# Three blocks of a macaron layer on eight cores: from three programs with barriers and timed stages to one program with a written order on each engine

## The chip, the cores and the metric

The kernel runs on the 8 NeuronCores of one Trainium2 chip. All cores run the same program on their own data: two cores share one of the four sequences, each giving the output for one part of it, and no core waits for another. The metric is the device time in microseconds of the slowest core, the median of several runs.

On a core five engines work side by side, each through its own list of instructions in order: TensorE (PE: matmuls and transposes, with the weight loads PEld beside them), VectorE (DVE), ScalarE (ACT), GpSimd (POOL) and SyncE (SP), which here issues all transfers. They meet at semaphores only: an instruction waits until a counter has reached a value.

## The reference

Per sequence `x` of 1024 tokens by 256, in float32, with `ffn` the same function and weights both times:

```python
x = x + 0.5 * ffn(layernorm(x))
x = x + attn(layernorm(x))
x = x + 0.5 * ffn(layernorm(x))
```

`ffn` is two layers, each of local attention and a feed-forward part:

```python
def _layer(x, wqkv, qs, ksc, wo, lg, lb, w1, b1, w2, b2):
    h = shift_token(x)              # upper half of the columns comes from the token before
    q, k, v = jnp.split(h @ wqkv, 3, axis=-1)      # 8 heads of 64
    q = l2norm(q) * qs; k = l2norm(k) * ksc
    q, k = rotary_xpos(q, k)
    o = local_attention(q, k, v)    # windows of 128, each with the window before it
    x = x + o @ wo
    h = layernorm(shift_token(x)) * lg + lb
    a, g = jnp.split(h @ w1 + b1, 2, axis=-1)      # 2 x 682 columns
    return x + (a * gelu(g)) @ w2 + b2
```

`attn` is causal attention with 16 heads of 16 over the whole sequence, with an rms norm and rotary tables on q and k. A core computes 5 of the 8 tiles of 128 tokens in the end; the tiles before them are its halo and are computed too where later stages need them.

## The kernel before

The work goes by tiles of 128 tokens. The program is three calls in a row: `local_block` ("ffn1", 2 layers of 8 tiles: 16 tiles), `attention_block` ("attn", 4 pairs of tiles, of which pairs 1 to 3 have queries) and `local_block` again ("ffn2", 6 tiles in the first layer, the first of them for its keys alone, and 5 in the second: 11 tiles). Names that begin with `ffn_` or `attn_` in the rows are those of the two functions. Each call takes its own buffers, loads what it needs from DRAM and leaves `x` in DRAM (`x_cur`, `x_res`); then `between_iterations` (L105) has all engines wait for each other, clears the semaphores and has them wait again.

Most products are split in two float32r parts, `hi` and `lo`, and take three matmuls (L636 to L638; L1501 to L1503). ACT writes `hi`, DVE `lo`.

The stages of a local tile, with the engine that has the long part of it: H transposes `x_tok` and `x_shift` (PE L644; ACT and DVE split it); A1 makes q, k and v (PE, 3 banks of 512 columns), ACT squares, DVE sums the squares and multiplies by the rotary tables (L997 to L1012), POOL adds both halves (L1143), AN takes the inverse root (POOL L1151) and scales q and k (POOL L1156), writing every head twice, side by side, into `ffn_qk_twice`; A2 transposes those on PE (L644, 16 of 128x128 a tile), so that both halves of the partitions hold the head. S and M find a maximum for each query from rough scores (PE L665, DVE L1029), C makes the scores (PE L687 to L690) and their exponentials (ACT L875), PV and D1, D2 the output of the attention. E1, EN and E2 are the layer norm (`ffn_hn`, DVE L1060 and L1071, ACT L901). FA, FB and F2 are the feed-forward part, for two tiles at a time (the last product reads `ffn_actT_hi` and `ffn_actT_lo`, POOL L1180).

In the attention block, rough scores for the maxima (PE L1537, DVE L1853, 160 of them), the scores (PE L1520, with masks L1524 and L1529), the exponentials (ACT L1697) and the sum over the values (PE L1553) take most of the time.

What sets the order: `whole_plan` gives every stage of every tile a time, the tile's "turn" plus the stage's offset from `SCHEDULES`, sorts all by it, and every engine walks the same plan and does its own part of each stage. An engine that comes to a stage whose input is late waits, and what stands behind it waits too. PSUM has 8 banks; a local block has 4 work banks that are used in turn, one for rough scores, two for scores, one for outputs.

SP issues transfers in the plan's order as well: weights in pieces through three slots of `ffn_staged`, the rotary tables (RT, a slot for each tile of a layer) and, after each change of a tile of `x`, the shift by one token (L519, L521: SBUF to SBUF), on which H and E1 wait.

## Time and profile before

| | us |
|---|---|
| runs: median (lowest to highest of 3) | 1205.3 (1195.65 to 1236.61) |
| profiled execution: span of its slowest core | 1233.8 |
| spans of the eight cores in it | 1207.4 to 1233.8 |
| its own time, as far as it is known: the run nearest to the span | 1236.61, 2.8 above the span |
| busy in the span: PE / PEld / DVE | 944.6 / 795.1 / 675.7 |
| busy in the span: ACT / POOL | 507.5 / 458.4 |

The profile gives no time of its own for the profiled execution, only its span, so the table sets the nearest of the three runs beside it. A span runs from the first to the last instruction of a core. Busy times leave out waits, branches and the issuing of transfers. The granted clock is the share of full speed that TensorE was given in a stretch.

### The profile page before, as it was taken

To read this page: it belongs to the slowest core of one execution; us is meant where nothing else is said; L and a number is where in the kernel's file an instruction comes from. 1 tells how busy PE (TensorE), PEld (TensorE's weight loads), DVE (VectorE), ACT (ScalarE), POOL (GpSimd) and SP (SyncE) were. 2 spreads that over 40 slices of the span, in tenths; PEclk is the share of its full clock that TensorE was granted. 3 is DMA by queue.
4 is the path that set the end of the run, shared out by engine and by line. 5 is a ranking of instruction groups with operands and counts; after the bars stand their busy time and mean duration, and the time that the engine had idled before them with its cause. 6 is when DMAs were issued, how large, how long until landed. Compare 5 with 4: busy or idle time off the path is not lost. (4 is left out here: it accounts for less than half of the span.)

```text
span 1233.8 us, 17215 instructions; the slowest of 8 cores (1207.4 to 1233.8 us)
## 1 busy us (share of the span) xinstructions
PE 944.6 (77%) x6022; PEld 795.1 (64%) x6022; DVE 675.7 (55%) x1888; ACT 507.5 (41%) x912; POOL 458.4 (37%) x529
## 2 busy tenths in 40 slices
PE   2479998899989999652588899981367878677896
PEld 1358887888888898552455555551356768566786
DVE  4756755545667463314688777023366734458542
ACT  2334453534454443211235666751134553335541
POOL 1757553545546520133320200000556412655221
PEclk9667887777888887765678999995677998888998
DMA  6300001000110000014000000007001110001000
GB/s 145 102 13 10 10 8 53 7 12 7 35 41 12 7 10 12 13 57 111 0 1 1 1 2 10 1 27 169 2 23 35 52 50 15 6 27 35 5 19 28
DMA packets 56596, 36.08 MB, mean 29 GB/s; under 512 B 31043, under 2 KB 51904, under 8 KB 56512
## 3 DMA queue, kind: packets, MB, share of 16 engines
q1 hardware_dynamic: 56512, 34.99, 10.6%
q8 instruction: 49, 0.80, 0.3%
q14 instruction: 35, 0.29, 0.1%
HBM read 28.62 MB, written 3.28 MB: 26 GB/s over the span
## 5 line engine op out<-in xcount | busy, mean ns | idle before, releaser
L1180 POOL TENSOR_TENSOR ffn_actT_lo<-ffn_act,ffn_actT_hi 128x256 fp32r<-128x256 f32 (+1 forms) x84 | 57.7, 691 | 167.4 <-ACT ffn_actT_hi L922 166.6
L1143 POOL TENSOR_TENSOR ffn_room<-ffn_room 128x512 f32<-128x512 f32 x53 | 67.6, 1276 | 137.6 <-DVE ffn_room L1012 137.6
L636 PE MATMUL ffn_work_ps<-ffn_hnT_hi,ffn_w_hi 128*128 128x256 f32 (+1 forms) x336 | 104.1, 311 | 10.2 <-issue 9.3
L644 PE MATMUL ffn_work_ps<-ident,ffn_qk_twice 128*128 128x128 f32 x424 | 76.3, 348 | 39.0 <-POOL ffn_qk_twice L1156 38.6
L1156 POOL TENSOR_TENSOR ffn_qk_twice<-ffn_room,ffn_inv 128x1024 f32<-128x1024 f32 x53 | 102.3, 1950 | 2.1
L637 PE MATMUL ffn_work_ps<-ffn_hnT_lo,ffn_w_hi 128*128 128x256 f32 (+1 forms) x336 | 102.6, 306 | 0.0
L638 PE MATMUL ffn_work_ps<-ffn_hnT_hi,ffn_w_lo 128*128 128x256 f32 (+1 forms) x336 | 102.3, 305 | 0.0
L1853 DVE CUSTOM_DVE_ANT_0 attn_s_ps<-attn_s_ps,attn_rough_mask 128x512 f32<-128x512 f32 (+3 forms) x160 | 91.3, 628 | 16.5 <-PE attn_s_ps L1537 16.2
L875 ACT ACTIVATE ffn_probs<-ffn_st_ps 128x512 f32<-128x512 f32 (+1 forms) x108 | 59.4, 558 | 87.9 <-PE ffn_st_ps L690 87.2
L644 PEld LDWEIGHTS ffn_work_ps<-ident,ffn_qk_twice 128*128 128x128 f32 x424 | 65.4, 181 | 46.2 <-POOL ffn_qk_twice L1156 44.8
L1083 DVE SCALAR_TENSOR_TENSOR ffn_act<-ffn_work_ps,ffn_b,ffn_act 128x256 f32<-128x256 f32 (+1 forms) x84 | 38.6, 463 | 94.5 <-PE ffn_work_ps L638 79.2
L636 PE MATMUL ffn_work_ps<-ffn_wqkv_hi,ffn_hT_hi 128*128 128x512 f32 x160 | 75.0, 469 | 19.8 <-DVE ffn_hT_lo L939 16.4
L704 PE MATMUL ffn_o_ps<-ffn_v,ffn_probs 128*128 128x65 f32 x416 | 86.2, 300 | 0.0
L689 PE MATMUL ffn_st_ps<-ffn_qA,ffn_kA 128*128 128x256 f32 (+1 forms) x216 | 82.6, 383 | 0.0
L1520 PE MATMUL attn_st_ps<-attn_qT,attn_kT 128*128 128x256 f32 x288 | 76.3, 347 | 6.2 <-ACT attn_probs L1697 5.4
L665 PE MATMUL ffn_s_ps<-ffn_kA,ffn_qA 128*128 128x256 f32 (+1 forms) x208 | 51.5, 333 | 37.5 <-DVE ffn_top L1029 36.5
L1151 POOL TENSOR_TENSOR ffn_inv<-ffn_inv,minus_half 128x16 f32<-128x16 f32 (+1 forms) x27 | 78.4, 2903 | 2.2
L636 PEld LDWEIGHTS ffn_work_ps<-ffn_hnT_hi,ffn_w_hi 128*128 128x128 f32 x336 | 69.3, 206 | 13.1 <-issue 11.4
L702 PE MATMUL ffn_o_ps<-ffn_v,ffn_probs 128*128 128x65 f32 x368 | 77.6, 297 | 0.0
L1029 DVE CUSTOM_DVE_ANT_0 ffn_s_ps<-ffn_s_ps,band 128x256 f32<-128x256 f32 (+1 forms) x176 | 69.0, 433 | 13.3 <-PE ffn_s_ps L665 13.0
L1520 PEld LDWEIGHTS attn_st_ps<-attn_qT,attn_kT 128*128 128x128 f32 x288 | 52.2, 200 | 30.8 <-ACT attn_probs L1697 18.6
L637 PE MATMUL ffn_work_ps<-ffn_wqkv_lo,ffn_hT_hi 128*128 128x512 f32 x160 | 71.2, 445 | 0.0
(205 smaller groups left out, 2752.4 us busy)
## 6 DMA issues: line engine op xcount, KB each, us to landing
ffn_staged<-in_L_ffn_wqkv SPq DMA_DIRECT2D x16, 384.0 KB, 5.3
ffn_staged<-in_L_ffn_w SPq DMA_DIRECT2D x16, 341.0 KB, 3.2
ffn_rot<-in_rope_local SPq DMA_DIRECT2D x27, 128.0 KB, 3.8
ffn_x_shift<-ffn_x_tok SPq DMA_DIRECT2D x47, 63.5 KB
ffn_staged<-in_L_ffn_wo SPq DMA_DIRECT2D x8, 256.0 KB, 4.5
ffn_staged<-in_L_ffn_w SPq DMA_DIRECT2D x4, 384.0 KB, 3.8
ffn_x_tok<-in_L_attn_x SPq DMA_DIRECT2D x8, 128.0 KB, 3.8
ffn_staged<-in_L_ffn_w SPq DMA_DIRECT2D x4, 256.0 KB, 4.0
```

Of the source, the lines that this page charges most:

```text
L636: eng.matmul(out, ahi, bhi, start=(k == 0), stop=False)
L637: eng.matmul(out, ahi, blo, start=False, stop=False)
L638: last = eng.matmul(out, alo, bhi, start=False, stop=(k == len(parts) - 1))
L644: last = eng.transpose(bank[0:src.shape[1], m * P:(m + 1) * P], src, c["ident"][:, :])
L689: eng.matmul(out3, kA[:, h, a, :], queries(qA, h), start=False, stop=False)
L702: eng.matmul(out[:, m, :], probs[:, (j - 1) % 2, h, P:2 * P], v1[:, of_v(j - 1), h, :], start=True, stop=False)
L704: last = eng.matmul(out[:, m, :], probs[:, j % 2, h, 0:P], v1[:, of_v(j), h, :], start=starts(j), stop=True)
L1029: last = eng.tensor_tensor_reduce(rough, rough, band[:, keys], 1.0, MASKED, ALU.add, ALU.max, top[:, n % 2, h:h + 1])
L1151: chain.step(eng.tensor_tensor(inv[:, n % 2, mine], inv[:, n % 2, mine], c["minus_half"][:, mine], ALU.pow))
L1156: eng.tensor_tensor(qk_twice[:, g], by_cos[:, g, :].rearrange("p (h a d) -> p h a d", a=1, d=HD) .to_broadcast([P, H, 2, HD]), inv[:, n % ...
L1520: last = eng.matmul(bank[:, m * PT:(m + 1) * PT], kT[:, h // 2, j * P:(j + 1) * P], qT[:, h // 2, h % 2, n % 2, :], start=True, stop=not m ...
L1853: last = eng.tensor_tensor_reduce(keys, keys, mask, 1.0, MASKED, ALU.add, ALU.max, to)
```

## The change

The three calls become one program in one block. There is no barrier and no clearing of semaphores in it; `x` stays in SBUF from the load to the output, and the two tables `x_cur` and `x_res` in DRAM are gone.

The common plan is gone too. `ORDER` holds for each engine a list of items of its own, and `WORK_BANKS` the bank of each use of the (now 5) work banks, rough scores among them. The buffers of the local blocks and those of the attention share SBUF (`local` and `global_`), so the first writes of each wait on semaphores for the last reads of the other. Attention's weights go through `staged` like all others. The local tiles are numbered through: 0 to 15, 16 to 21 and 22 to 26 (before: ffn1, and the two layers of ffn2). New names of stages: AM is the scaling of q and k, G the copy of the activated values, Z the last product of the feed-forward part; of the attention N, B1, BV, BI, BM, BP, B2 are its projections up to the transposed q and k, U the rough scores, MM the maxima, CC the scores, PP the sum over the values, OO, R, DD, Y the output, Q1 and Q2 the norm that ends it.

Operations that change, counted over the program: q and k are written once, side by side, instead of twice each (`qk`, 53 operations of 128x8x64 for 53 of 128x1024), so PE has 216 transposes of them for 424; the copy of q to the upper partitions is made by ACT (52 new, 64x4x128). The sine part is one DVE operation instead of two (53 for 106). The norm (`hn`, 52) and its scale and offset (52) go from DVE to ACT, with 26 more copies there and one more small operation a tile on POOL (26). The rotary tables have 2 slots instead of 8. PE has 5,136 instructions in its list where it had 5,348, DVE 1,715 for 1,894, ACT 1,049 for 918, POOL 581 for 542, SP 228 for 267. The table loads of ACT stay at 26.

**PE, end of the first block.** Before, the last of the first block and the first of the attention (`h_tok` is the normed input of the attention, `wqk` its weights):

```order
L636 MATMUL ffn_work_ps<-ffn_w_hi,ffn_actT_hi 128x256
L637 MATMUL ffn_work_ps<-ffn_w_lo,ffn_actT_hi 128x256
L638 MATMUL ffn_work_ps<-ffn_w_hi,ffn_actT_lo 128x256
L499 UNCONDITIONAL_BRANCH
L1496 UNCONDITIONAL_BRANCH
L1509 MATMUL attn_work_ps<-ident,attn_h_tok 128x128 x4
L1501 MATMUL attn_work_ps<-attn_wqk_hi,attn_hT_hi 128x256
```

Now, at the second pair of tiles (N.1), while the last products of tiles 12 to 15 are still to come:

```order
L835 MATMUL work_ps<-wv_hi,hT_lo 128x256
L841 MATMUL work_ps<-ident,h_tok 128x128 x4
L841 MATMUL work_ps<-ident,qk_parts 128x128 x4
L833 MATMUL work_ps<-w_hi,actT_hi 128x256
L834 MATMUL work_ps<-w_lo,actT_hi 128x256
```

The attention's projections of its early pairs stand between products of the feed-forward part; the last pair of the attention follows the last such product.

**PE, end of the attention.** Before, its last product, and the first of the next block:

```order
L1503 MATMUL attn_work_ps<-attn_wo_hi,attn_oT_lo 128x256
L1456 UNCONDITIONAL_BRANCH
L631 UNCONDITIONAL_BRANCH
L644 MATMUL ffn_work_ps<-ident,ffn_x_tok 128x128
L644 MATMUL ffn_work_ps<-ident,ffn_x_shift 128x128
L636 MATMUL ffn_work_ps<-ffn_wqkv_hi,ffn_hT_hi 128x512
```

Now, from the last sum over the values (`a_probs`) on:

```order
L1040 MATMUL o_ps<-a_probs,a_v 17x256 x16
L841 MATMUL work_ps<-ident,qk 128x128 x4
L841 MATMUL work_ps<-ident,o_raw 128x128 x2
L841 MATMUL work_ps<-ident,qk 128x128 x8
L841 MATMUL work_ps<-ident,a_o_tok 128x128 x4
L841 MATMUL work_ps<-ident,qk 128x128 x4
L833 MATMUL work_ps<-wqkv_hi,hT_hi 128x512
L834 MATMUL work_ps<-wqkv_lo,hT_hi 128x512
L835 MATMUL work_ps<-wqkv_hi,hT_lo 128x512
```

The projections of q and k of tiles 16 and 17 stand earlier, inside the attention; their transposes (`qk`, 4 for each half of the heads) and the projections of tiles 18 and 19 stand around the end of the attention.

**POOL, one local tile.** Before, an early tile of the first block:

```order
L1143 TENSOR_TENSOR ffn_room<-ffn_room 128x512 x2
L1149 TENSOR_SCALAR ffn_inv<-ffn_ss 128x16
L1151 TENSOR_TENSOR ffn_inv<-ffn_inv,minus_half 128x16
L1156 TENSOR_TENSOR ffn_qk_twice<-ffn_room,ffn_inv 128x1024 x2
L1123 TENSOR_TENSOR ffn_rot<-ffn_rot,ffn_qk_scale 128x2x64
```

Now:

```order
L1692 TENSOR_TENSOR by_cos<-by_cos,by_sin 128x512
L1699 TENSOR_SCALAR inv<-ss 128x16
L1701 TENSOR_TENSOR inv<-inv,minus_half 128x16
L1692 TENSOR_TENSOR by_cos<-by_cos,by_sin 128x512
L1712 TENSOR_TENSOR qk<-by_cos,inv 128x8x64 x2
```

The inverse root stands between the two additions, and the two scalings write half as much.

The diff, cut to its core (almost every line of the file is new; the long tables are shown by a line or two):

```diff
-    nc.all_engine_barrier()
-    for run in runs:
-        nc.gpsimd.sem_clear(run)
-    nc.all_engine_barrier()
...
+N_WORK, N_ST, N_O = 5, 2, 1
+
+ORDER = {
+    "SP": (
+        "WD.0 X.0 WD.1~2 X.1 KS RT.0 X.2 RT.1 X.3 KE X.4 WD.3 X.5 KP XN.0 X.6 WD.4 X.7 KT XN.1~2 WD.5 XN.3~4 WD.6 XN.5 "
+        "WD.7 RT.2 XN.6 WD.8~10 RT.3~6 XN.7 WD.11 RT.7 D2.0 WD.12 D2.1 WD.13~14 RT.8 WD.15 D2.2 RT.9 D2.3 WD.16 D2.4 "
...
+        "Q2.1.1 WD.39 Q2.2.0~1 WD.40~41 RT.18~19 WD.42 RT.20 Q2.3.0~1 RT.21~22 WD.43 RT.23 WD.44 D2.17 WD.45 D2.18 "
...
+def order_of(engine):
+
+    items = []
+    for word in ORDER[engine].split():
+        stage, *index = word.split(".")
+        if index and "~" in index[-1]:
+            first, last = index[-1].split("~")
+            items += [(stage, *map(int, index[:-1]), i) for i in range(int(first), int(last) + 1)]
+        else:
+            items.append((stage, *map(int, index)))
+    return items
...
-        plan = [item for _, item in sorted(timed, key=lambda x: x[0])]
+    todo = {engine: order_of(engine) for engine in ("SP", "PE", "ACT", "DVE", "POOL")}
...
-        rot = sb("rot", [P, 4, HELD, HD])
-        qk_twice = sb("qk_twice", [P, 2, H, 2, HD])
+        rot = sb("rot", [P, RR, 4, HD])
+        qk = sb("qk", [P, 2, H, 2, HD])
...
+        with ExitStack() as local:
+            qA, qB, kA, kB = (sb(f"{x}{y}", [P, H, RQ, P], F32R, local) for x in "qk" for y in "AB")
...
+        with ExitStack() as global_:
+            kT = sb("kT", [P, KQ, T], F32R, global_)
...
+                    if stage == "RT":
+                        if n >= RR:
+                            for g in normed(n - RR):
+                                use = ("qkv", n - RR, g)
+                                sp.wait_ge(work.freed(use), work.turn(use))
+                        load(rot_in[n % RR], rot[:, n % RR, :, :],
+                             a["rope_local"].rearrange("f (t p) d -> p f t d", p=P)[:, :, tile_of(n), :])
...
-                        if stage == "A2":
-                            for g in normed(n):
-                                eng.wait_ge(qk_done.semaphore, qk_done.value((n, g)))
-                                for half in range(2):
-                                    transposes(("qk"[g], n, half), [
-                                        qk_twice[:, g, h, :, :].rearrange("p a d -> p (a d)")
-                                        for h in range(half * HP, (half + 1) * HP)])
+                    if stage == "A2":
+                        half = at[1]
+                        eng.wait_ge(qk_sem, qk_done.last([(n, g) for g in normed(n)]))
+                        transposes(("qk", n, half), [qk[:, n % 2, h, :, :].rearrange("p a d -> p (a d)")
+                                                     for h in range(half * HP, (half + 1) * HP)])
...
+                            eng.wait_ge(hi_sem, hi_done.value(("q", n, half)))
+                            eng.activation(qA[HD:P, heads, n % RQ, :], qA[0:HD, heads, n % RQ, :].bitcast(F32), ACT.Copy)\
+                               .then_inc(hi_sem, 1)
...
-                                eng.tensor_tensor(qk_twice[:, g],
-                                                  by_cos[:, g, :].rearrange("p (h a d) -> p h a d", a=1, d=HD)
-                                                  .to_broadcast([P, H, 2, HD]),
-                                                  inv[:, n % 2, g * H:(g + 1) * H].rearrange("p (h a d) -> p h a d", a=1, d=1)
-                                                  .to_broadcast([P, H, 2, HD]), ALU.mult).then_inc(qk_sem, 1)
+                        eng.tensor_tensor(qk[:, n % 2, :, g, :], by_cos[:, g, :].rearrange("p (h d) -> p h d", d=HD),
+                                          inv[:, n % 2, g, :].rearrange("p (h d) -> p h d", d=1).to_broadcast([P, H, HD]),
+                                          ALU.mult).then_inc(qk_sem, 1)
...
+                    if stage == "EN":
+                        t, m = tile_of(n), before(n)
+                        eng.wait_ge(rstd_sem, rstd_done.value(n))
+                        if m is not None:
+                            eng.wait_ge(low_sem, low_done.value(m))
+                        for k, x in enumerate((x_tok[:, t, 0:P], x_shift[:, t, :])):
+                            last = eng.activation(hn[:, k * P:(k + 1) * P], x, ACT.Identity, bias=shift_by[:, n % 2:n % 2 + 1],
+                                                  scale=rstd[:, n % 2:n % 2 + 1])
+                        last.then_inc(hn_sem, 1)
...
-                        sp.dma_start(xc[:, tiles(n), :], pair_of(x_cur, n)).then_inc(x_in[n], 16)
-                            sp.dma_start(pair_of(x_cur, n), xc[:, tiles(n), :]).then_inc(x_out[n % NP], 16)
+                    if stage == "Q2":
+                        p, t = at
+                        sp.wait_ge(a_out_sem, a_out_done.value((p, t)))
+                        if t:
+                            sp.wait_ge(a_out_sem, a_out_done.value((p, 0)))
+                        elif p - 1 in QUERY_PAIRS:
+                            sp.wait_ge(a_out_sem, a_out_done.value((p - 1, 1)))
+                        shift_x(2 * p + t, x_moved)
```

## Rows read from the trace of the kernel before

**Rows 1.** The page: span, busy time of each engine, granted clock in 40 slices.

```profile
span 1233.8 us, 17215 instructions; the slowest of 8 cores (1207.4 to 1233.8 us)
PE 944.6 (77%) x6022; PEld 795.1 (64%) x6022; DVE 675.7 (55%) x1888; ACT 507.5 (41%) x912; POOL 458.4 (37%) x529
...
PEclk9667887777888887765678999995677998888998
```

**Rows 2.** Spans and mean granted clock of two of the eight cores.

```profile
core 1: 1210.4 us, clock 0.835
...
core 5: 1233.8 us, clock 0.813
```

**Rows 3.** The page's chain that ended last, by engine, shares of the span.

```profile
PE 13%; POOL 6%; DVE 4%; issue 3%; DMA 2%; ACT 2%; SPq 1%; POOLq 0%; DVEq 0%; ACTq 0%
```

**Rows 4.** Core 5 by stretches: length, PE, PEld, DVE, ACT, POOL (instructions), PEclk, DMA.

```profile
0.00:90.00 90.00, 40.04 (x144) 31.42 (x145) 50.27 (x110) 27.09 (x43) 45.82 (x63) 0.76 0.36 88
90.00:460.00 370.00, 341.26 (x2162) 311.25 (x2162) 227.62 (x633) 167.08 (x300) 190.32 (x205) 0.79 0.07 18
460.00:548.00 88.00, 68.11 (x433) 63.77 (x431) 24.33 (x66) 23.19 (x49) 13.49 (x23) 0.73 0.04 12
548.00:650.00 102.00, 50.27 (x188) 37.33 (x188) 66.08 (x213) 25.37 (x46) 37.75 (x44) 0.65 0.18 48
650.00:800.00 150.00, 134.96 (x1030) 85.29 (x1030) 98.51 (x326) 96.97 (x166) 10.29 (x12) 0.97 0.01 3
800.00:846.00 46.00, 28.80 (x240) 16.82 (x238) 12.62 (x28) 17.13 (x32) 1.87 (x4) 0.84 0.20 57
846.00:960.00 114.00, 63.44 (x296) 51.76 (x297) 55.34 (x124) 36.03 (x62) 57.01 (x57) 0.71 0.19 46
960.00:1234.00 274.00, 217.69 (x1537) 197.50 (x1535) 140.95 (x391) 114.60 (x217) 101.87 (x122) 0.91 0.09 27
```

**Rows 5.** The same for core 6, one stretch.

```profile
90.00:460.00 370.00, 326.09 (x2368) 294.07 (x2367) 235.86 (x665) 177.75 (x321) 195.00 (x211) 0.96 0.07 19
```

**Rows 6.** Timeline, first block to attention: start, duration, engine, operation [idle before].

```profile
544.33 0.30 PE L638 MATMUL ffn_work_ps<-ffn_w_hi,ffn_actT_lo 43*128 43x256 f32 x1
...
561.89 1.11 PE L1509 MATMUL attn_work_ps<-ident,attn_h_tok 128*128 128x128 f32 x4 [17.26 <-DVE attn_h_tok L1772]
```

**Rows 7.** Timeline from the attention to the third block.

```profile
830.95 0.28 PE L1503 MATMUL attn_work_ps<-attn_wo_hi,attn_oT_lo 128*128 128x256 f32 x1
...
855.09 0.77 PE L636 MATMUL ffn_work_ps<-ffn_wqkv_hi,ffn_hT_hi 128*128 128x512 f32 x1 [9.95 <-DVE ffn_hT_lo L939]
```

**Rows 8.** Timeline of PE at the start.

```profile
24.62 0.77 PE L636 MATMUL ffn_work_ps<-ffn_wqkv_hi,ffn_hT_hi 128*128 128x512 f32 x1 [6.45 <-DVE ffn_hT_lo L939]
```

**Rows 9.** Groups of instructions: xcount | busy us, mean ns | idle before, releasers.

```profile
L1156 POOL TENSOR_TENSOR ffn_qk_twice<-ffn_room,ffn_inv 128x1024 f32<-128x1024 f32 x53 | 102.3, 1950 | 2.1
L644 PE MATMUL ffn_work_ps<-ident,ffn_qk_twice 128*128 128x128 f32 x424 | 76.3, 348 | 39.0 <-POOL ffn_qk_twice L1156 38.6 <-ACT ffn_qB L883 0.4
L1143 POOL TENSOR_TENSOR ffn_room<-ffn_room 128x512 f32<-128x512 f32 x53 | 67.6, 1276 | 137.6 <-DVE ffn_room L1012 137.6
L1853 DVE CUSTOM_DVE_ANT_0 attn_s_ps<-attn_s_ps,attn_rough_mask 128x512 f32<-128x512 f32 (+3 forms) x160 | 91.3, 628 | 16.5 <-PE attn_s_ps L1537 16.2
L1853 DVE DVE_READ_ACCUMULATOR2_ANT attn_top_of_block<- 128x1 f32 x128 | 18.0, 140 | 0.0
L1537 PE MATMUL attn_s_ps<-attn_kT,attn_qT 128*128 128x512 f32 (+3 forms) x160 | 62.5, 436 | 6.9 <-DVE attn_top_of_block L1853 3.6 <-DVE attn_top L1853 2.0
L822 ACT ACTIVATE ffn_qA<-ffn_work_ps 128x512 fp32r<-128x512 f32 x52 | 29.1, 593 | 54.0 <-PE ffn_work_ps L644 54.0
L1071 DVE TENSOR_SCALAR ffn_hn<-ffn_work_ps,ffn_lng,ffn_lnb 128x128 f32<-128x128 f32 x52 | 18.9, 406 | 13.0 <-ACT ffn_hnT_hi L901 12.9
```

**Rows 10.** Waits of PE for the shift (total, times, longest); its transfers' landing.

```profile
PE ffn_work_ps L644 <- DMA ffn_x_shift<-ffn_x_tok: 25.9, 4, 17.5
DMA to landing us min/median/max: 2.7/4.5/5.1
```

2912 lines of the change are left out of this document (1381 added, 1531 removed), and 167 rows, old and new, of tables (ORDER, SCHEDULES).

## The prediction, made before the changed kernel had run

> **What bounds the kernel now.** I read the page first [rows 1], then the cores [rows 2], the chain [rows 3], the stretches [rows 4, 5], the seams between the blocks on the timeline [rows 6 to 8], and the prices of operations last [rows 9, 10].
>
> TensorE is busy for 944.6 of 1233.8 us, 77%, and the next engine, VectorE, for 55% [rows 1]. In the chain that ended last PE has the largest share, 13%, but POOL, DVE, transfers and issue follow [rows 3]: the bound changes with the place. So I look at where PE's 289 idle us lie [rows 4]. From 90 to 460 us, the steady part of the first block, it idles 28.7 of 370 us (7.8%), and from 650 to 800 us, in the attention, 15.0 of 150: there PE is the limit. The rest lies at the edges: 50.0 us from 0 to 90, 71.6 from 460 to 650 around the first seam (19.9 and 51.7), 67.8 from 800 to 960 around the second (17.2 and 50.6), and 56 from 960 to the end. The seams themselves are empty for less: PE ends the first block at 544.6 and begins the attention at 561.9, after 17.3 us [rows 6]; it ends the attention at 831.2 and has its first large product 23.9 us later [rows 7]. The larger part is the running down before a seam and the filling up behind it. In the sparse stretches the clock is also low, 0.65 from 548 to 650 us and 0.71 from 846 to 960, against 0.97 in the attention [rows 4].
>
> **The sum.** It is made against the span of the profiled execution, 1233.8 us, whose core 5 is 23 us longer than core 1 [rows 2]; that is 28.5 us (2.4%) above the median of the three runs, 1205.3. I divide the result by 1233.8 and multiply by 1205.3 at the end.
>
> *Transposes removed.* PE makes 208 fewer of `qk_twice`, at 76.3 / 424 = 0.180 us each: 37.4 us [rows 9]. Where PE waits anyway that is worth nothing. About 7 of the 27 tiles are worked on while it waits (at the start and behind the second seam), so I take 20/27, 28 us. The ends are 0 and 37.
>
> *The start.* PE's first large product comes at 24.6 us [rows 8], and the other 65 us hold 25 us of waits, since one tile after another goes through POOL's additions, inverse root and scaling. Before that product it stood for 6.45 us [rows 8]. Now PE's list has the projections of five tiles among those waits, and the fourth piece of their weights is loaded ahead of the first shift. I take 20 us before the first product and half of the other waits, so 33 for 50: a gain of 17. The ends are 0 and 32 (6.45 us earlier, and all 25).
>
> *The first seam.* The early pairs' projections now stand between feed-forward products. What remains is the last pair, which needs the last tile, and meanwhile the rough scores of pair 1. Those are VectorE's: 91.3 / 160 = 0.571 and 0.140 to read the maximum, 0.711 us each, 32 of them 22.8 us, while PE needs 62.5 / 160 = 0.391, so 12.5 [rows 9]. That leaves PE 10 us idle. On the rest of the stretch I put the steady idle share, 7.8% of some 178 us, 14. From 71.6 to 24 is a gain of 48. The ends are the empty seam alone, 17, and all but the 14, so 57.
>
> *The second seam.* This overlaps less. The local buffers share SBUF with the attention's, and only two tiles' projections of q and k stand inside the attention; their transposes follow the last scores. But the weights are in place, tiles 18 and 19 need only pair 2, and 23.9 us of emptiness [rows 7] give way to about 25 us of products. The pipeline still has to fill: a tile's chain on POOL was 2 x 1.276 and 2 x 1.950 us and the root [rows 9]. I leave 30 of the 67.8 us, a gain of 38, near the middle of the ends: 13 (half the emptiness) and 55.
>
> *The clock behind the seams.* Core 5 takes 341.3 / 2162 = 0.158 us of PE for an instruction at clock 0.79 [rows 4], core 6 326.1 / 2368 = 0.138 at 0.96 [rows 5], 13% less for 0.17. Of the 113.7 us in the two sparse stretches [rows 4], brought from 0.65 and 0.71 to about 0.79, that saves 8%, 9 us. The ends are 0 and 15.
>
> *Added and moved.* ACT gets 52 copies of q at 0.593 us, taken from its copy out of PSUM [rows 9], 31 us, the norm and 26 copies. It goes from 507 to some 570 us, still far below PE, and the work beside it hides it while PE is the limit; in the 7 tiles of the ramps two copies a tile lengthen the way to the scores by 8 us. Against that, POOL writes half as much: if 128x8x64 takes what the 128x512 addition takes, 1.276 for 1.950 [rows 9], that is 36 us less in all and 9 in those 7 tiles. VectorE loses the scale and offset of the norm, 18.9 us [rows 9], and is not the limit where it had them. Together nothing, with -8 and +9 as ends. If PE stopped being the limit in the steady part, ACT's 60 us would be what to look at first. The DRAM copies of `x` and the two barriers are in the seams.
>
> Together 28 + 17 + 48 + 38 + 9 = 140 us. The span is 1233.8 - 140 = 1094, the time 1094 x 0.977 = **1069 us**. The lower ends give 0 + 0 + 17 + 13 + 0 - 8 = 22 us, thus 1184; the upper ones 37 + 32 + 57 + 55 + 15 + 9 = 205 us, thus 1005. It is not likely that all terms end on one side. From the steady parts and from the end I take nothing.
>
> **The rivals.**
>
> *The clock stays low.* PE would be dense nearly everywhere, and the cores of a die would then share their clock: where core 5 had 0.79 [rows 4], core 6 had 0.96 [rows 5]. In 650 to 800 us core 5 had 0.97 and from 960 on 0.91 [rows 4]; brought to 0.79, those lose the 9.5% by which core 6 got through more instructions (2368 for 2162), the second by about 0.6 of that: 0.095 x (135 + 131) = 25 us. That gives a span of 1119 and 1093 us. For it: the sparse stretches of others may be what let some cores run faster. Against it: 0.97 with PE busy for 90% of 650 to 800 us. The Trainium skill ("TensorE: Matmul & The Clock Gate", in the part on the HAM clock gate) says that a current limit holds all of a die at 13/16 of the full clock while three of its cores run dense matmuls. By that rule this case would be the outcome; the trace agrees with its size on core 5, 0.79, and not with its reach, as core 6 of the same die had 0.96 then.
>
> *PE is the limit from end to end.* With 907 us of PE work, less 9 for the clock, at the steady share of 92.2% [rows 4], 20 us before it and 7 of run-out: 1001 us of span, 978 us. For it: each engine has its own order, with what has most behind it first. Against it: five tiles a layer in the last block leave few independent items, and 56 of 274 us are idle there.
>
> *The blocks do not overlap.* The shared SBUF puts waits where the barriers were: then the transposes (28), the start (17), the 17 of the first seam and 13 of the second remain, 75 us: 1159, so 1132 us. For it: the order's piece at the second seam. Against it: at the first, products of both blocks stand mixed.
>
> *Slower: one queue for all transfers.* SP issues weights, tables and shifts in one fixed order, and the tables now have 2 slots for 8, so each of their loads from the third on waits for the projections of the tile two before. A wait for a weight slot or a table stands before the shifts that H and E1 need. If the real times run off the order, every tile pays. Now PE waits for shifts 4 times, 25.9 us, and a shift lands 4.5 us after its issue [rows 10]. From (140 + 25) / 27 = 6.1 us a tile on it is slower by 2%, and at 6.5 the span is 1094 + 176 = 1270 and the time 1240 us. Against it: before, nearly all such waits lay at the edges, the longest of 17.5 us in the first tile.
>
> **The numbers.** A difference of 2% (24 us) is about what a measurement of this kernel can tell from none. The chances: the forecast 0.44, clock low 0.20, PE bound throughout 0.13, no overlap 0.14, SP's queue 0.09. The likeliest is 1069. The range, 1005 to 1150 us, holds the first two, half of the third and most of the fourth; SP's queue, the far part of the third (0.07) and of the fourth (0.03) are left out, 0.19. Faster by over 2% (below 1181): 0.44 + 0.20 + 0.13 and 0.10 of the fourth, 0.87. Within 2%: 0.04 of the fourth and 0.03 of the fifth, 0.07. Slower: the other 0.06.
>
> **What would show it.** In the profile of the changed kernel: 216 transposes of `qk` with about 38 us; PE's first large product near 20 us; no gap of PE above some 5 us where the attention begins, and DVE at 90% or more during the first rough scores; behind the attention a stretch of some 60 us in which PE is busy for half to two thirds; ACT near 570, POOL near 430 us; PE's busy time near 900 and its idle time near 195 us. Many waits of PE or DVE for `x_shift`, or of POOL for `rot`, would show SP's queue; PE's busy time of 930 and more with a mean clock at or below 0.8, the clock. The forecast would be wrong by its main step if the idle time moved from the seams into the steady stretches: five lists that fit durations other than the real ones would do that, and no row here excludes it.

## The result and the profile after

| | us |
|---|---|
| the changed kernel, median of 4 runs (lowest to highest) | 1026.5 (1023.7 to 1029.6) |
| the kernel before, with one run more beside it, median of 4 | 1220.8 (1195.7 to 1236.6) |
| ratio, with its 95% interval | 0.8558 (0.8519 to 0.8597) |
| profiled execution of the changed kernel: span | 1023.9 |

The ratios leave out disturbed runs, and the first profile of the kernel before was such a run: its cores stood at 0.81 of the clock for long stretches, cores 0, 1, 4 and 5 through most of the first block. Another profile of it, taken with the first experiments below, has a span of 1195.6 us. All comparisons from here on use that one and call it "before, second profile". Its page, first the busy times and then the granted clock in 40 slices (each digit one slice, in tenths, 9 for 90% or more):

```profile
span 1195.6 us, 17215 instructions; the slowest of 8 cores (1186.7 to 1195.6 us)
PE 889.9 (74%) x6022; PEld 741.6 (62%) x6022; DVE 672.8 (56%) x1888; ACT 506.7 (42%) x912; POOL 460.4 (39%) x529
PEclk9669998999999999656779999985769989888998
```

And the page of the changed kernel, to be read against [rows 1]:

```profile
span 1023.9 us, 17912 instructions; the slowest of 8 cores (1020.0 to 1023.9 us)
PE 859.4 (84%) x5814; PEld 721.2 (70%) x5814; DVE 623.9 (61%) x1713; ACT 568.1 (55%) x1047; POOL 425.6 (42%) x577
PEclk9879899999989999899589898899779699889598
```

PE is busy for 30.5 us less and idle for 164.5 us where it was idle for 305.7 (span less busy time): 141 of the 172 us between the spans are idle time that is gone. To see where, core 1 of before (second profile) and core 3 of the changed kernel by stretches (length, then busy us and instructions of PE, PEld, DVE, ACT and POOL, the granted clock, the transfers' share):

```profile
0.00:90.00 90.00, 39.20 (x148) 30.72 (x149) 49.74 (x111) 27.09 (x44) 45.88 (x63) 0.79 0.34 88
90.00:445.00 355.00, 311.55 (x2261) 280.35 (x2261) 228.14 (x644) 172.55 (x310) 194.07 (x209) 0.97 0.07 19
445.00:605.00 160.00, 89.36 (x500) 75.86 (x499) 80.55 (x249) 40.08 (x82) 48.70 (x62) 0.71 0.13 36
605.00:792.60 187.60, 168.16 (x1287) 104.87 (x1285) 109.30 (x359) 115.88 (x200) 11.24 (x14) 0.96 0.02 5
792.60:905.00 112.40, 50.93 (x201) 40.35 (x201) 51.98 (x104) 28.95 (x49) 47.32 (x51) 0.65 0.26 65
905.00:1195.60 290.60, 230.73 (x1634) 209.46 (x1632) 153.11 (x423) 122.20 (x229) 113.17 (x130) 0.91 0.09 25
```

```profile
0.00:90.00 90.00, 45.29 (x188) 34.77 (x189) 56.80 (x139) 35.99 (x60) 55.83 (x85) 0.87 0.33 78
90.00:400.00 310.00, 277.96 (x2004) 252.92 (x2004) 198.30 (x538) 199.15 (x358) 159.68 (x207) 0.94 0.10 28
400.00:560.00 160.00, 137.01 (x904) 109.40 (x902) 120.66 (x367) 87.46 (x174) 57.16 (x86) 0.89 0.09 22
560.00:700.00 140.00, 125.51 (x927) 77.92 (x926) 76.71 (x228) 81.15 (x143) 18.29 (x25) 0.90 0.08 20
700.00:800.00 100.00, 83.57 (x554) 70.27 (x555) 67.04 (x176) 59.25 (x102) 52.02 (x66) 0.90 0.12 31
800.00:1024.00 224.00, 190.02 (x1244) 175.93 (x1243) 104.44 (x269) 105.14 (x215) 82.66 (x111) 0.85 0.07 20
```

Length less PE's busy time is its idle time, before and after: start 50.8 and 44.7 us; steady part of the first block 43.5 and 32.0; first seam 70.6 and 23.0; attention 19.4 and 14.5; second seam 61.5 and 16.4; the rest of the last block 59.9 and 34.0. The seams give 93 of the 141 us, the end 26, the steady part and the attention 16, the start 6. The seams themselves have closed. Where [rows 6] has 17 us between the blocks, PE's longest stop is now 3.1 us, and where [rows 7] has 23.9 us from the attention's last product to the next large one, the last sum over the values (L1040) is followed by transposes and, 2.6 us after its end, by a large product of the next block, with the attention's output still to come:

```profile
490.70 16.76 PE L997 MATMUL work_ps<-kT,qT 128*128 128x512 f32 x29 [3.10 <-DVE hT_lo L1532]
702.84 1.97 PE L1040 MATMUL o_ps<-a_probs,a_v 128*17 128x256 f32 x32
704.74 0.66 PE L841 MATMUL work_ps<-ident,qk 128*128 128x128 f32 x4
707.38 0.48 PE L833 MATMUL work_ps<-wqkv_hi,hT_hi 128*128 128x512 f32 x1
710.69 0.28 PE L833 MATMUL work_ps<-awo_hi,oT_hi 128*128 128x256 f32 x1
```

### The profile page after: what moved, and what is told of

Same layout as the page of the kernel before. It is cut to its first block and busy times, and to the rows that moved or that the text cites. A ratio compares the mean times of both kernels' runs of the same rounds, so it can differ in the third digit from the quotient of the medians.

```text
span 1023.9 us, 17912 instructions; the slowest of 8 cores (1020.0 to 1023.9 us)
## 1 busy us (share of the span) xinstructions
PE 859.4 (84%) x5814; PEld 721.2 (70%) x5814; DVE 623.9 (61%) x1713; ACT 568.1 (55%) x1047; POOL 425.6 (42%) x577
## 5 line engine op out<-in xcount | busy, mean ns | idle before, releaser
L1583 DVE CUSTOM_DVE_ANT_0 work_ps<-work_ps,rough_mask 128x512 f32<-128x512 f32 (+3 forms) x160 | 91.3, 631 | 28.4 <-PE work_ps L997 28.2
L833 PE MATMUL work_ps<-hnT_hi,w_hi 128*128 128x256 f32 (+1 forms) x336 | 100.7, 300 | 3.6 <-DVE hnT_lo L1462 2.4
L835 PE MATMUL work_ps<-hnT_hi,w_lo 128*128 128x256 f32 (+1 forms) x336 | 99.0, 295 | 0.0
L834 PE MATMUL work_ps<-hnT_lo,w_hi 128*128 128x256 f32 (+1 forms) x336 | 98.6, 294 | 0.0
L833 PE MATMUL work_ps<-wqkv_hi,hT_hi 128*128 128x512 f32 x160 | 75.9, 474 | 14.1 <-DVE hT_lo L1370 10.5
L929 PE MATMUL o_ps<-v,probs 128*128 128x65 f32 x416 | 81.2, 285 | 0.7 <-ACT probs L1168 0.4
L1017 PE MATMUL st_ps<-qT,kT 128*128 128x256 f32 x288 | 74.2, 352 | 7.2 <-ACT a_probs L1313 5.9
L912 PE MATMUL st_ps<-qA,kA 128*128 128x256 f32 (+1 forms) x216 | 80.2, 373 | 0.0
L1701 POOL TENSOR_TENSOR inv<-inv,minus_half 128x16 f32<-128x16 f32 (+1 forms) x27 | 78.2, 2896 | 2.2
L927 PE MATMUL o_ps<-v,probs 128*128 128x65 f32 x368 | 72.8, 281 | 3.7 <-DVE o_tok L1431 3.7
L834 PE MATMUL work_ps<-wqkv_lo,hT_hi 128*128 128x512 f32 x160 | 71.9, 450 | 0.0
L1313 ACT ACTIVATE a_probs<-st_ps 128x512 f32<-128x512 f32 x96 | 54.8, 597 | 30.5 <-PE st_ps L1017 17.0
```

The source lines that it names most:

```text
L833: eng.matmul(to, ahi, bhi, start=(k == 0), stop=False)
L834: eng.matmul(to, ahi, blo, start=False, stop=False)
L835: last = eng.matmul(to, alo, bhi, start=False, stop=(k == len(parts) - 1))
L912: eng.matmul(to, kA[:, h, n % RQ, :], ring_of(qA, h, own, n), start=False, stop=False)
L927: eng.matmul(to[:, m, :], probs[:, (n - 1) % 2, h, P:2 * P], v1[:, (n - 1) % VR, h, :], start=True, stop=False)
L929: last = eng.matmul(to[:, m, :], probs[:, n % 2, h, 0:P], v1[:, n % VR, h, :], start=starts(n), stop=True)
```

## The experiments

In every run the kernel before was timed on the same chip and took about 1199 us there, except where said. Ratios are to it. The program of `old_order_bar`, `old_order_5_banks` and `both_barriers` keeps all work of the changed kernel; only lists, banks and waits differ.

### One seam undone, the other, both with barriers, and the kernel before again

The edit of `seam1_apart` and `seam2_apart` moves rows of `ORDER` alone. On PE, at the first seam (the second likewise):

```diff
-... N.0 E2.13 D2.15 Z.5.0~1 F.6.0~1 B1.0.0 F.6.2~3 BV.0.0 F.6.4~5 E2.14 B1.0.1 ...
+... E2.13 D2.15 Z.5.0~1 F.6.0~5 E2.14 Z.6.0 E2.15 Z.6.1 F.7.0~5 Z.7.0~1 N.0 B1.0.0 BV.0.0 B1.0.1 ...
```

> The changed program with one thing undone: on PE, ACT, DVE and POOL every item of the attention and of the last block stands behind every item of the first block; inside the blocks the order is the same, there is no barrier, and SP's order is as it was. My theory: at the first seam the gain came from mixing the blocks, as the forecast had it (48 us of PE's idle time there, 17 of them the empty seam itself). Then this takes 25 to 45 us more than the changed kernel's 1026.5, 1050 to 1070 us, with a gap of PE of over 10 us between the last product of the first block and the first large product of the attention. Rival: the missing barrier alone is the gain, since each engine now runs ahead by its own list; then it stays within 10 us of 1026.5. If half the forecast's term was clock, PE's idle time grows by less than 20 us and the granted clock behind the seam falls below 0.8.

Measured: 1054.1 us, ratio 0.8789 (0.8761 to 0.8817), 26 to 28 us above the changed kernel. In the profile PE's gap in front of the attention is shorter than I had it, 4.55 us, but more follow:

```profile
469.35 0.94 PE L841 MATMUL work_ps<-ident,h_tok 128*128 128x128 f32 x4 [4.55 <-DVE h_tok L1520]
471.81 0.55 PE L833 MATMUL work_ps<-wqk_hi,hT_hi 128*128 128x256 f32 x1 [1.52 <-issue]
477.53 0.55 PE L833 MATMUL work_ps<-wqk_hi,hT_hi 128*128 128x256 f32 x1 [2.83 <-DVE by_sin L1552]
```

> The same at the second seam alone: every item of the last block stands behind every item of the attention on PE, ACT, DVE and POOL. My theory: the forecast's term of 38 us of idle time at the second seam is order too, so 20 to 38 us more than 1026.5, 1046 to 1065 us; PE's first large product of the last block comes over 10 us after the last sum over the values, where it is 2.7 us now. Rival: tiles 16 and 17 stand ahead in the changed order only by two projections, and what fills the ramp comes after the attention anyway: at most 10 us more.

Measured: 1054.3 us, ratio 0.8796 (0.8768 to 0.8824), also 27 to 28 us. The first large product of the last block comes at 714.05, 11 us after the last sum over the values ends. On PE only three projections of tiles 16 and 17 and the transposes ahead of them changed sides, with what the other engines do for them. That this is worth 27 us because the whole filling up behind them starts later is my reading, and was not tested by itself.

`both_barriers` adds to both:

```diff
+        def at_seam(eng, engine, i):      # i: the item's place in the engine's list
+            if i == SEAMS[engine][0]:
+                for t in range(2):
+                    use = ("z", last_group[1], t)
+                    eng.wait_ge(work.freed(use), work.turn(use))
+            if i == SEAMS[engine][1]:
+                eng.wait_ge(a_out_sem, a_out_done.value((last_pair, 1)))
```

> Both seams apart, and in addition PE, ACT, DVE and POOL each wait at the first seam until the last two tiles of the first block are done and at the second until the attention's last tile is normed and written: the barriers of the kernel before, in the changed program. By the forecast's terms (48 and 38 us of idle time, 9 of clock) it takes 95 us more than 1026.5, about 1120 us. If the barriers are more than that of the 194 us between the two kernels, 1150 or more; if the seams were a small part and the order inside the blocks or the clock the large one, 1070 or less.

Measured: 1085.2 us, ratio 0.9054 (0.9021 to 0.9088): 58 to 59 us above the changed kernel, as much as both lists alone (28 + 28), so these waits cost next to nothing once the blocks are apart. This lies between the 1120 of the forecast's terms and the 1070 named for small seams. The seams of the kernel before have a second part that these waits do not bring back: from the last product of the first block to the first large one of the attention it takes 29 us (505.6 to 534.96) before and 7.6 us (463.5 to 471.1) here, and from the attention's last product 24.4 us (792.7 to 817.1) and 5.5 us (737.9 to 743.4). The first of these, in the second profile of before and then here:

```profile
505.18 0.41 PE L638 MATMUL ffn_work_ps<-ffn_w_hi,ffn_actT_lo 43*128 43x256 f32 x1
534.96 0.55 PE L1501 MATMUL attn_work_ps<-attn_wqk_hi,attn_hT_hi 128*128 128x256 f32 x1 [10.41 <-DVE attn_hT_lo L1800]
```

```profile
463.19 0.28 PE L846 MATMUL work_ps<-w_hi,actT_lo 128*128 128x256 f32 x1
471.13 0.55 PE L844 MATMUL work_ps<-wqk_hi,hT_hi 128*128 128x256 f32 x1 [1.54 <-issue]
```

Together the two seams are 41 us shorter here. In the kernel before, the clearing of semaphores, `x` through DRAM and the next block's setup and weights stand there; how the 41 us divide among them was not measured. With 59 for the mixing, the seams are worth about 100 us, 59 by experiment and 41 read from two traces; the forecast had 48 + 38 + 9.

> The kernel before, unchanged, on the chip of the three runs beside it. It settles whether its granted clock is its own. In its first profile cores 0, 1, 4 and 5 were granted 0.81 in nearly every 10 us of the dense stretch of the first block, while cores 6 and 7 and all eight cores of the changed kernel were granted 1.00. Theory: the program's density and the alignment of its cores bring that level, so it shows again here, mean clocks of 0.81 to 0.84, and in none of the three kernels beside it. Rival: it varies from chip to chip and run to run; then the clock here differs by more than 0.03 from 0.81 to 0.84, or kernels of the changed program beside it show 0.81 as well.

Measured: 1199.4 us (ratio 1.0014, 0.9991 to 1.0037), mean clock 0.873 to 0.876 on all eight cores and 0.97 in the dense stretch of the first block. The rival is right: the 0.81 of the first profile belonged to that execution and not to the kernel.

### The old order in the new program

The local items stand in the order of the old plan. On PE around the first transposes of tile 9, as it is and as the old turns have it:

```diff
-E2.5 Z.1.0 D1.7 Z.1.1 D2.7 F.2.0~1 H.9 A1.8.2 A1.9.0~1 F.2.2~3 H.10 A1.9.2 H.11 A2.8.0~1 F.2.4 A1.10.2 F.2.5 ...
+D2.4 S.7.2 E2.3 H.9 PV.5.1 A1.8.2 S.7.3 F.1.0~5 M.7 A2.8.0~1 D1.5 A1.9.0~1 C.6.0~2 PV.6.0 C.6.3 S.8.0 Z.1.0~1 ...
```

> The program of both_barriers (1085.2 us), in which now the items of the first and of the last block stand on every engine in the order of the common plan of the kernel before, its times and turns; the attention keeps the changed order. Two things differ from the old plan because there are 4 slots for v and 2 for the tables: the product for v of a tile stands behind the sum of the tile three before, and the tables of the last block are loaded later. The work banks are used in turn, rough scores in one of their own, as before. Both_barriers lies 114 us below the kernel before (1199.4), 42 in the first block and 60 in the last, 19 of these behind the second seam. Theory: the order inside the blocks, from which the forecast took nothing, carries what the halved transposes (28), the start and the clearing of semaphores do not: then this is 30 to 60 us slower than both_barriers, 1115 to 1145 us, and the idle time of PE in the last block grows most. Rival: the order inside the blocks does nothing and the 114 us are transposes, moved work and cheaper seams: within 10 us of 1085.

Measured: 1205.7 us, ratio 1.004 (1.0022 to 1.0057), 120 us above `both_barriers` and twice what I expected at most. PE has 208 fewer transposes than the kernel before, cheap seams, less work on DVE, and the program is as slow. PE's waits show why (total, times, longest):

```profile
PE work_ps L842 <- POOL qk L1717: 40.4, 10, 16.4
PE work_ps L889 <- DVE top L1423: 40.2, 32, 4.7
PE work_ps L842 <- DMA x_shift<-x_tok: 35.0, 4, 24.2
PE st_ps L913 <- ACT probs L1171: 31.7, 18, 7.3
PE work_ps L842 <- ACT hn L1190: 19.9, 4, 7.2
```

The first two are the kernel before's first two as well:

```profile
PE ffn_work_ps L644 <- POOL ffn_qk_twice L1156: 40.1, 20, 10.4
PE ffn_s_ps L665 <- DVE ffn_top L1029: 38.1, 29, 3.9
```

> The program of old_order_bar (1205.7 us; its fast runs 1.004 of the kernel before), with one difference: the local work and the rough scores share all five work banks in turn, where the rough scores had one bank alone. In old_order_bar PE waits 40.2 us, 32 times, for the maxima that DVE takes from that one bank, and in the kernel before 38.1 us, 29 times; in both_barriers this wait is not among the first. If the banks are what the order lives on, these 40 us come back: 1160 to 1175 us. If the order itself is the loss (POOL's scaling 40.4 us, the exponentials 31.7, the norm on ACT 19.9), PE meets the next late input in its list instead: 1185 or more.

```diff
-    "01230123014442430123044414230123440441230124434014230123440412430123014442301423...
+    "01234012340123401234012340123401234012340123401234012340123401234012340123401234...
```

Measured: 1190.4 us, ratio 0.9923 (0.9896 to 0.995), 15 us better. The wait for the maxima has fallen from 40.2 to 11.3 us, and others have grown, the scaling from 40.4 to 59.8 us and the exponentials from 31.7 to 35.3: PE meets the next late input. So in this program the order inside the blocks, with the banks chosen for it, is worth 105 us (1190.4 to 1085.2). That is the price of the old order here, with 4 slots for v and 2 tables; how much the old plan would gain with its own slots was not tried, as SBUF is full.

### The banks in the new order

```diff
+                        before_it = rough_before.get((n, hp))
+                        if before_it:
+                            use = ("s", *before_it)
+                            eng.wait_ge(work.freed(use), work.turn(use))
                         bank = work.fill(eng, ("s", n, hp))[:, :].rearrange("p (m k) -> p m k", m=2)
```

> The changed kernel (1026.5 us), in which PE does not begin a pair of rough scores of a local tile before DVE has taken the maximum of the pair before it, as with the one bank of the kernel before. Six items of DVE's list stand elsewhere so that this cannot lock up. Each such wait is about one round from PE to DVE, 1 to 1.4 us, for 103 pairs. Theory: the order of the changed kernel has rough scores beside other work, so PE waits for about half of them, 30 to 60 us more, 1055 to 1085. Rival: the cost in the kernel before came from the order (four pairs nearly in a row), and here it stays under 15 us.

The run also moves three items of DVE's list (S.0.3, S.1.2 and S.13.1), so that the waits cannot lock up.

Measured: 1154.3 us, ratio 0.9623 (0.9598 to 0.9649), 124 to 128 us above the changed kernel, twice the theory's upper end. Its first wait, against 38.1 us in the kernel before:

```profile
PE work_ps L894 <- DVE top L1426: 86.2, 61, 5.2
```

Part of the rest is the clock: its slowest core has a mean of 0.842, the changed kernel 0.898. The new order needs several rough scores under way at a time; in the old order, five shared banks in place of one for the rough scores were worth 15 us. The two edits are not the same, but both say that order and banks have to be chosen together.

### The transposes

```diff
+                        for m, x in enumerate(heads):
+                            eng.transpose(bank[:, m * P:(m + 1) * P], x, ident[:, :])
                         transposes(("qk", n, half), heads)
```

> The changed kernel with each of the 216 transposes of q and k made twice, one behind the other into the same bank; nothing else changes. It gives the removed 208 back to PE. The forecast priced them at 0.180 us (before) and took three quarters, 28 us. The profile of the changed kernel has 0.147 for one of 216, 31.8 us. Theory: PE is the limit in most places, so 20 to 32 us more than 1026.5. Rival: a pair of transposes hides in PE's 164 us of idle time, since the copies behind them wait for other things; then under 15 us. If the clock answers to it, the mean granted clock moves by more than 0.01.

Measured: 1031.4 us, ratio 0.8599 (0.8569 to 0.8629), against 0.8573 (0.8551 to 0.8595) of the changed kernel on the same chip: 0 to 5 us more. The rival holds. The second set is there in the profile and takes its time:

```profile
L876 PE MATMUL work_ps<-ident,qk 128*128 128x128 f32 x216 | 34.0, 282 | 9.5 <-ACT v L1127 7.0 <-DVE by_sin L1396 1.7 <-DVE top L1422 0.7
L841 PE MATMUL work_ps<-ident,qk 128*128 128x128 f32 x216 | 33.9, 281 | 0.0
```

Yet PE's busy time rises by 7.5 us only, from 862.9 to 870.4, so the rest took some 26 us less, at a higher clock: 0.910 to 0.918 on the eight cores instead of 0.892 to 0.903. Twelve transposes of the identity, further down, show such a rise of the clock by themselves.

### The start

```diff
-WD.0 X.0 WD.1~2 X.1 KS RT.0 X.2 RT.1 X.3 KE X.4 WD.3 X.5 KP XN.0 X.6 WD.4 X.7 KT XN.1~2 WD.5 ...
+WD.0 X.0 WD.1~2 X.1 KS RT.0 WD.3 X.2 XN.0 RT.1 X.3~5 XN.1~2 KE X.6 XN.3 WD.4 X.7 XN.4 KP WD.5 KT ...
```

> The changed kernel with another order of the first 20 us: SP issues the fourth piece of the first weights and the first shift ahead of the other tiles of x, of the masks and of the pads, DVE norms tile 0 ahead of the first weights, POOL builds the masks later. In the changed kernel tile 0 is normed at 9.8 us, its shift is issued at 14.0 and PE's first transpose waits for it until 22.1, so the first large product comes at 23.9 where the forecast had 20. Theory: the shift stands behind 512 KB of masks and pads and 13 issues; here the first large product comes at 17 to 19 us, and the time falls by 2 to 6 us (the weights' last part then ends the wait). Rival: what follows in the first 90 us is held by POOL's and DVE's chains for each tile, so the end does not move by more than 1 us.

Measured: 1029.0 us, ratio 0.8583 (0.8562 to 0.8604), no difference from 0.8573. PE's first transpose comes 5.4 us earlier, its first large product 2.6 us (at 21.29, not at the 17 to 19 expected), and the end does not move. From 90 us on the stretches of both are alike. The rival holds.

```profile
16.70 0.48 PE L842 MATMUL work_ps<-ident,x_tok 128*128 128x128 f32 x1 [16.70 <-DMA x_shift<-x_tok]
21.29 0.76 PE L834 MATMUL work_ps<-wqkv_hi,hT_hi 128*128 128x512 f32 x1 [3.90 <-DVE hT_lo L1371]
```

> The changed kernel, unchanged, as the comparison for the three beside it on the same chip: 1023 to 1030 us with clocks of 0.89 to 0.91 on all cores, as in its first profile.

Measured: 1030.2 us median, four of its six runs between 1025.6 and 1031.5; in the other two, 1049.3 and 1058.4 us, the four cores of one die had mean clocks of 0.81 to 0.87.

### PE kept busy while it waits

With the doubled transposes the clock had been higher. In the changed kernel one wait stood in front of a long slow stretch: first PE's timeline, then the stretches around it (the clock stands behind the parenthesis that closes POOL's instructions):

```profile
949.73 0.41 PE L927 MATMUL o_ps<-v,probs 128*128 128x65 f32 x2 [1.41 <-DVE o_tok L1431]
```

```profile
940.00:948.00 8.00, 7.73 (x66) 6.84 (x65) 2.36 (x8) 4.85 (x9) 1.12 (x3) 1.00 0.07 17
948.00:950.00 2.00, 0.59 (x7) 0.47 (x5) 1.17 (x5) 0.69 (x3) 0.76 (x2) 1.00 0.00 0
950.00:976.00 26.00, 26.00 (x130) 25.94 (x129) 4.20 (x12) 5.61 (x13) 2.11 (x6) 0.50 0.01 2
```

```diff
+                def keep_busy(stage, at, times):
+                    ...
+                    for _ in range(times):
+                        eng.transpose(bank[:, 0:P], ident[:, :], ident[:, :])
...
+                    if (stage, *at) in KEEP_BUSY:      # {("A1", 9, 0): 32, ("S", 9, 1): 8, ...}, 87 items
+                        keep_busy(stage, at, KEEP_BUSY[stage, *at])
```

> The changed kernel with PE kept busy while it waits: ahead of 87 items of its list, those where it waited for an input by 0.27 us or more in the profile of core 3 (the start and waits for a bank left out), it transposes the identity into the bank that the item is about to fill, 801 times in all, about four fifths of the wait at 0.115 us each; the item then overwrites the bank. No result depends on them. In the changed kernel a wait is often followed by a stretch at half clock: 1.41 us of waiting at 948.3 us and then 0.50 until 977, with PE busy all the time. By the mean clocks PE stood at 1.2 GHz for about 300 us of the kernel before, 273 of both_barriers and 210 of the changed kernel. Theory: the gain of the change counts a second time through the clock, and each us less at half clock gives back up to half a us where PE is the limit: if the 210 us fall to 120, the time falls by 20 to 40 us, to 985 to 1005. Rival: what sets the clock is not PE's idling but something else (another engine, the kind of products), or the fillers make it late: the mean clock stays within 0.01 of 0.897 and the time is 1027 or more, up to 1060 if they stand in the way. transposes_twice is a hint for the theory: 34 us more of transposes, mean clock 0.915 for 0.896, and 1 to 5 us more time.

Measured: 1015.2 us median, ratio 0.8362 (0.8304 to 0.8421). The kernel before took 1207.6 to 1226.2 us beside it, so this ratio makes the gain look larger than it is; by the times it is 11 to 15 us, and the spans say 12 (1012.3 for 1023.9). That is less than the 20 to 40 expected. The clocks are 0.948 to 0.959, so the theory has the direction right and the rival is out. By the estimate at the end of this text the time at half clock fell from 209 to 103 us, so most of it had not been setting the end. Its profile, core 3, still has the one wait that could not be filled in its own bank, and behind it the slow stretch:

```profile
939.35 0.53 PE L964 MATMUL o_ps<-v,probs 128*128 128x65 f32 x2 [1.39 <-DVE o_tok L1468]
938.00:970.00 32.00, 30.65 (x152) 30.62 (x153) 6.31 (x20) 8.82 (x22) 3.83 (x9) 0.52 0.00 1
```

The last run fills that too:

```diff
+                    if (stage, *at) == ("PV", 25, 1):
+                        keep_busy("D1", [25], 12)
```

> The kernel of gaps_filled (0.8362 of the kernel before) with one wait more filled: ahead of the second sum over the values of tile 25, where PE waited 1.39 us for the output bank (at 939.35 us in its profile), it transposes the identity 12 times into the bank of the transposes that follow. On all eight cores that wait was followed by about 30 us, 938 to 970, at a mean granted clock of 0.52 to 0.67 with PE busy for 31 to 32 of 32 us. Theory: the idle time of PE in front of a stretch sets its clock, so that stretch now has 0.9 or more and the span is 8 to 15 us shorter, 995 to 1004 us. Rival: that stretch is dense with products of F and runs at half clock for another reason; then its clock stays below 0.7 and the span at 1003 to 1012 us.

Measured: 1001.6 us (1000.5 to 1003.8), ratio 0.8359 (0.8341 to 0.8376), and a span of 998.7 where the one before had 1012.3. The two ratios are alike because the kernel before was slower beside the other run; the traces tell the two apart. The last product ahead of the wait ends at 937.96 us in the one (core 3) and at 937.68 in the other (core 1), and from there to the end of the span it takes 74.3 and 61.0 us. The twelve transposes and the same stretch, core 1:

```profile
937.52 1.50 PE L884 MATMUL work_ps<-ident 128*128 128x128 f32 x12
938.00:970.00 32.00, 31.08 (x275) 30.30 (x274) 11.51 (x34) 13.50 (x34) 6.96 (x16) 1.00 0.03 10
```

275 instructions for 152 in 32 us, at 1.00 for 0.52, and so on all eight cores (273 to 277): 1.5 us of work for nobody gave back 13 us. It is the fastest kernel of this study, 2.5% below the changed kernel and 16.4% below the one before.

## Why the prediction was right or wrong

Forecast 1069, range 1005 to 1150, measured 1026.5: the direction and the seams were right, and 43 us were missed. That the sum came no further off is in part luck. Three of its terms, 54 us (28 + 17 + 9), gave 6 to 11 us, while 42 us of idle time in places from which it took nothing went away as well.

- **The seams**, 48 + 38 of idle time. Right: 47.6 and 45.1 us by the stretches above, and about 100 us in time (59 for the mixing, by experiment; 41 for what the end of a block costs by itself, from the traces). The working had errors that cancelled. The rough scores of pair 1 were priced at 0.711 us each for DVE; the 29 in a row take 16.76 us, 0.578 each. And the second seam overlaps more than I thought possible with shared SBUF.
- **The transposes**, 28 us. Wrong, and the step that failed is "About 7 of the 27 tiles are worked on while it waits", by which the work of the other 20 counted in full. Given back to PE in the new order they cost 0 to 5 us: the end moves by that little while 34 us of transposes are added and the mean clock rises from 0.90 to 0.91 or 0.92. What they cost in the old order was not run.
- **The start**, 17 us. Too high: idle time fell by 6 us, and 40 more instructions were done by 90 us. The first large product came at 23.85 us, not at 20, since the shift of tile 0 waited behind other issues; and `start_earlier` shows that 2.6 us of its date do not matter for the end.
- **The clock behind the seams**, 9 us. Wrong in kind. The mean rose from 0.876 to 0.898, but mostly in stretches where PE had been idle half the time. In the last block it even fell, from 0.91 to 0.85. PE's time without q and k's transposes is 816.5 us before and 827.6 after: no gain. What the clock could give was left: the filled waits show at least 25 us of it.
- **Added and moved**, 0 us. ACT 568 for 570 and POOL 426 for 430 came out, and PE waits 8.9 us for `hn`, which ACT now makes. With the old order this wait is 19.9 us. What the moved work is worth by itself was not run.
- **Nothing from the steady parts and from the end.** This is the main miss: 16 us of idle time in the steady part and the attention, 26 in the end. I read the first profile's 7.8% as PE's own limit. The second profile has 12.2% there (43.5 of 355), and so did [rows 5] already: core 6, at 0.96, idles 43.9 of its 370 us, 11.9%, where core 5, at 0.79, idles 28.7. The low clock had covered the waits. The experiments put the order inside the blocks, with its banks, at 105 us in this program.
- **The signs named beforehand.** 216 transposes took 31.8 us (I said 38); no gap above 5 us at the first seam, right; DVE in the first rough scores 18.0 of 18 us, right; behind the attention, 712 to 772 us, PE is busy for 46.2 of 60, more than the half to two thirds I gave; PE busy 859 and idle 164.5 us for 900 and 195.
- **The rivals.** PE the limit from end to end (978 us) did not come, though the truth lies between it and the forecast. The low clock did not come in the four timed runs: the level of 0.81 is nowhere in the profile of the changed kernel, and all eight cores have 0.97 to 0.98 from 300 to 400 us with PE busy for 92 of 100. The Trainium skill ("TensorE: Matmul & The Clock Gate", the note on the peak-current limiter in the part on the HAM clock gate) gives 13/16 as the clock to budget for dense products on all cores; the trace of the changed kernel disagrees, with 0.97 on eight dense cores. No overlap (1132) did not come; `both_barriers` shows what it would have been, 1085. SP's queue did not come: PE waits 7 times for a shift, 33.3 us, of which the first takes 22.1 and the other six 11.2 together.

How the 173 us from 1199.4 to 1026.5 divide: the mixing of the blocks 59 (by experiment), the end and the beginning of each block 41 (from the traces), all within the blocks the 73 that are left. Of the 73, the transposes are 0 to 5 by `transposes_twice`. The rest is the order with its banks, together with the moved work; `old_order_5_banks`, with everything but order and mixing, is only 9 us below the kernel before. The parts do not add to a sum, since each was taken away in the presence of others. Open stays what the moved work is worth by itself.

## What to carry to other kernels

A list for each engine pays where items of different tiles and blocks may pass each other, and here only as the PSUM banks allowed it: count the banks with the order. Take a profile's steady idle share as a limit only after a second execution at the full clock has shown it too. Where TensorE is the limit, read the clock behind each of its waits of 1 to 2 us: some of them cost ten times their length, and a dozen transposes of the identity into the bank that is about to be filled take that away.

## What the hardware did that I had not expected

- The clock in the stretch behind a wait counts more than the wait. If the clock has only its two levels, 1.2 and 2.4 GHz, a mean c over a span means (1 - c) x 2 x span at the lower one: 296 us before (0.876), 270 in `both_barriers` (0.875), 364 in `one_rough_at_a_time` (0.842), 209 in the changed kernel (0.898), 185 with the doubled transposes (0.910), 103 with the waits filled (0.949) and 66 with one more (0.967, core 7). The Trainium skill says in "TensorE: Matmul & The Clock Gate", in the part on the HAM clock gate, that the gate follows how busy the engine has been of late. The trace agrees for the fall, with 1.41 us without work and then 0.50. It does not for what follows, as PE was busy for all of the 26 us at 0.50.
- The longer wait does not have the longer slow stretch: one of 2.28 us, which ended at 201.1 us, was followed by 8 us at 0.59 and 0.56 (202 to 210), and then by 1.00.
- "Busy" is not work. In the first rough scores PE shows 17.30 of 18 us busy with 31 instructions, at clock 0.50; DVE is the limit, with 18.00:

```profile
490.00:508.00 18.00, 17.30 (x31) 8.80 (x32) 18.00 (x61) 0.00 (x0) 2.45 (x3) 0.50 0.00 0
```

- The level of 0.81 is in no profile of the experiments but one, that of `one_more_wait_filled`, where PE is busy for 90% of the span: cores 0 to 3 have it at times, cores 4 to 7 never. From 254 to 272 us, cores 3 and 7:

```profile
254.00:272.00 18.00, 18.00 (x113) 16.67 (x112) 9.52 (x18) 9.15 (x22) 15.71 (x21) 0.81 0.06 15
254.00:272.00 18.00, 16.68 (x124) 15.05 (x123) 12.54 (x23) 10.22 (x22) 17.83 (x20) 1.00 0.10 23
```

  There the trace agrees with the 13/16 of the Trainium skill ("TensorE: Matmul & The Clock Gate", the same note on the peak-current limiter) on one die and not on the other. What makes it come and go stays open.
- In the first profile the eight cores of the kernel before had mean clocks of 0.811 to 0.836, in the second 0.873 to 0.876. Such clocks come back: in five of nine executions of it beside `one_more_wait_filled`, 1224.7 to 1227.9 us for 1198.3 to 1201.6, the four cores of one die had 0.809 to 0.834, and the other four 0.867 to 0.878.
